# A three-layer feature-crossing tower: h in PSUM, 26 split tiles in place of 16, GpSimd making some of the low parts

**Trace summary.** One profiled execution on the slowest core, in us unless ns is written; L12 is line 12 of the kernel. 1 busy time (PEld: TensorE's weight loads), 2 busy tenths in 40 slices (PEclk: granted clock), 3 DMA queues, 4 the chain that ended last, 5 costly groups with the idle time before them and its releaser, 6 DMA issues.

```text
span 1352.7 us, 15351 instructions
## 1 busy us (share of the span) xinstructions
PE 1274.2 (94%) x3608; PEld 675.4 (50%) x3608; DVE 1233.7 (91%) x1066; ACT 611.0 (45%) x759; POOL 731.1 (54%) x613
## 2 busy tenths in 40 slices
PE   0499999999998999999999999999999999999998
PEld 0255555555554555555555555455555555555542
DVE  0599999999998999999999999899999999999950
ACT  1245444455443445544444555444455544444532
POOL 5425566655554665556566655356665555562210
PEclk9999999999999999999999999999999999999999
DMA  7885566665555665555566655456665555566100
GB/s 131 158 165 113 123 126 139 140 129 110 108 111 105 138 140 124 110 108 111 114 136 139 140 119 111 85 111 136 138 140 122 109 111 109 116 138 137 33 0 1
DMA packets 70283, 156.73 MB, mean 116 GB/s; under 512 B 47404, under 2 KB 58156, under 8 KB 62423
## 3 DMA queue, kind: packets, MB, share of 16 engines
q1 hardware_dynamic: 60022, 153.86, 54.5%
q0 software_dynamic: 10240, 2.64, 1.6%
HBM read 152.57 MB, written 3.87 MB: 116 GB/s over the span
## 4 chain that ended last, share of the span: by engine, by line
PE 50%; DVE 21%; issue 15%; ACT 9%; POOL 3%; DMA 2%; DVEq 0%; ACTq 0%; POOLq 0%; SPq 0%
PE ps_layer L614 47%; DVE z L526 18%; ACT h L426 6%; DVE z_lo L534 3%; PE ps_m L634 3%; ACT z_hi L412 3%; POOL emb L357 2%; DMA emb<-table,rows_now 2%; POOL fold L374 0%; DMA bases_sb<-bases 0%; POOL fold L369 0%; ACT w_hi L402 0%; ACT z L446 0%; DVEq L524 0%; DVEq L522 0%
## 5 line engine op out<-in xcount | busy, mean ns | idle before, releaser
L614 PE MATMUL ps_layer<-z,w_all 128*128 128x512 f32 (+1 forms) x1984 | 898.1, 594 | 54.3 <-DVE z L526 54.3
L526 DVE TENSOR_TENSOR z<-x_quad,h 128x1024 f32<-128x1024 f32 x640 | 775.6, 1259 | 11.5 <-ACT h L419 6.1
L614 PEld LDWEIGHTS ps_layer<-z,w_all 128*128 128x128 f32 (+1 forms) x1984 | 377.1, 190 | 431.7 <-issue 389.5
L412 ACT ACTIVATE z_hi<-z 128x1024 fp32r<-128x1024 f32 (+1 forms) x256 | 270.8, 1058 | 651.6 <-DVE z L526 624.6
L357 POOL DMA_INDIRECT emb<-table,rows_now x320 | 427.8, 1337 | 137.9 <-issue 111.8
L534 DVE TENSOR_TENSOR z_lo<-z,z_hi 128x1024 fp32r<-128x1024 f32 (+1 forms) x256 | 331.3, 1294 | 8.2 <-ACT z_hi L412 8.1
L614 PE MATMUL ps_layer<-z_hi,w_hi 128*128 128x512 f32 (+1 forms) x512 | 279.8, 546 | 19.6 <-DVE z_lo L534 18.0
L369 POOL TENSOR_TENSOR fold<-r 128x256 f32<-128x256 f32 x64 | 78.1, 1221 | 379.3 <-ACT r L472 345.0
L614 PE MATMUL ps_layer<-z_lo,w_hi 128*128 128x512 f32 (+1 forms) x512 | 203.1, 397 | 0.0
L614 PE MATMUL ps_layer<-z_hi,w_lo 128*128 128x512 f32 (+1 forms) x512 | 202.3, 395 | 0.0
L426 ACT ACTIVATE h<-ps_layer,bias 32x512 f32<-32x512 f32 x256 | 173.9, 679 | 4.0
(11 more groups left out here) (23 smaller groups left out, 119.4 us busy)
## 6 DMA issues: line engine op xcount, KB each, us to landing
x_quad<-x_rows SPq DMA_DIRECT2D x128, 640.0 KB, 13.7
x_shift<-x_rows SPq DMA_DIRECT2D x96, 546.0 KB
x_self<-x_rows SPq DMA_DIRECT2D x96, 78.0 KB
x_rows<-x_t SPq DMA_DIRECT2D x352, 10.0 KB, 1.4
emb<-table,rows_now POOLq DMA_INDIRECT x320
w_all<-w SPq DMA_DIRECT2D x12, 160.0 KB, 7.2
w_all<-w SPq DMA_DIRECT2D x4, 144.0 KB, 7.3
x_rows<-x_t SPq DMA_DIRECT2D x32, 8.0 KB, 1.4
```

Source lines behind the costliest of these rows:

```text
L412: nc.scalar.activation(z_hi[k][0:job.parts, 0:job.n, :], z[kind][k][0:job.parts, 0:job.n, :], ACT.Copy).then_inc(hi_made, 1)
L526: nc.vector.tensor_tensor(z[job.kind][k][0:rows, 0:job.n, :], x, h.rearrange("p (o n) -> p o n", o=1).broadcast_to([rows, job.n, CH]), ALU ...
L614: mm = nc.tensor.matmul(ps[bank][:], w[0:rows, at + t, :], v[0:rows, t, :], start=j is jobs[0] and t == 0 and p == 0, stop=j is jobs[-1] a ...
```

**Timings so far.**

| | before |
|---|---|
| time, median of 3 runs | 1357.77 us |
| profiled execution: time, span | 1354.55 us, 1352.7 us |
| granted TensorE clock, share of full | 0.999 |
| TensorE (PE) busy, matmuls | 1274.2 us, 94% |
| VectorE (DVE) busy | 1233.7 us, 91% |
| ScalarE (ACT) busy | 611.0 us, 45% |
| GpSimd (POOL) busy | 731.1 us, 54% |
| of that 320 gathers, mean | 427.8 us, 1337 ns |
| ScalarE, 256 high parts | 270.8 us, mean 1058 ns |

**Computes.**

```python
e = jnp.stack([tbl_f[ids[:, f]] for f in range(39)], axis=1)     # (1024, 39, 16)
h = e
for i, (W, b) in enumerate(zip(Ws, bs)):
    z = jnp.einsum('bfd,bgd->bfgd', e, h)
    cur = relu(jnp.einsum('bfgd,fgl->bld', z, Wr) + b)           # l = 128
    if i != 2:
        h, direct = cur[:, :64], cur[:, 64:]
    else:
        direct = cur
    outs.append(direct)
z = jnp.concatenate(outs, axis=1).sum(-1)                        # (1024, 256)
h = concatenate([z, dense_ctx], axis=1)
y = relu(relu(h @ W_top1 + b_top1) @ W_top2 + b_top2) @ W_top3
```

**Modification.** h goes from two SBUF pairs (h1, h2) to one pair of PSUM banks, used by both layers in turn. Tiles come in three kinds: N (fp32), S (split, product written to PSUM, low part by VectorE) and Q (split, product in SBUF, low part by GpSimd). Per chunk 26 tiles are split (12 S, 14 Q) and 21 not; before 16 and 31. Gathers have two buffers and are issued in two pieces among GpSimd's other work; its sum of layer 2 runs one chunk later. `dense` lies in x_quad, and the dense network uses freed banks.

```diff
-RING = (4, 4)
+NAT, DSPLIT, PSPLIT = range(3)
+KINDS = "NSQ"
+EARLY = 3
+RING = (4, 2, 4)
...
 GROUPS = {0: "N2 S2 N2 N1",
-          1: "N2 S2 N2 N2 S2" + " N2 N2 S2 N2 N2",
-          2: "N2 S2 N2 N2 S2" + " N2 S2 N2 S2 N2"}
+          1: "Q2 N2 S2 Q2 N2" + " Q2 N2 S2 Q2 N2",
+          2: "Q2 N2 S2 Q2 N2" + " S2 N2 Q2 S2 N2"}
...
-        h1, h2 = sb("h1", [P, 2, CH]), sb("h2", [P, 2, CH])
+        h = [pb("h_straight"), pb("h_turned")]
+        z_ps = ctx.enter_context(nc.psum_tensor("z_ps", [P, 2, CH], F32))
+        ps_m = [pb("ps_m"), ps[0], h[0], h[1]]
...
+        def z_of(job, c, q):
+            if job.kind == DSPLIT:
+                return z_ps[0:job.parts, 0:job.n, :]
+            z = z_nat if job.kind == NAT else z_pool
+            return z[ring(job, c, q)][0:job.parts, 0:job.n, :]
...
+            def split_lo(job, c, q):                       # GpSimd
+                wait_apart(pool, hi_made[PSPLIT], count(job, c))
+                nc.gpsimd.tensor_tensor(part(z_lo, job, c, q), z_of(job, c, q), part(z_hi, job, c, q).bitcast(F32),
+                                        ALU.subtract).then_inc(lo_made[PSPLIT], 1)
...
-                    sum_dims(0, sum01, r01, r01_made, r01_used, c)
-                    if not (last and q + 3 >= QS):
-                        gather(c + 3)
-                    sum_dims(1, sum2, r2, r2_made, r2_used, c)
+                    split_lo(lo1[0], c, q)
+                    split_lo(lo1[1], c, q)
+                    sum_dims(0, sum2, r2, r2_made, c + 1, r2_used, c)
+                    split_lo(lo1[2], c, q)
+                    split_lo(lo1[3], c, q)
+                    if more:
+                        gather_rows(c + 3, q + 3)
+                        gather(q + 3, 0, 6)
+                    split_lo(lo2[0], c, q)
+                    split_lo(lo2[1], c, q)
+                    sum_dims(1, sum01, r01, r01_made, c + 2, r01_used, c)
+                    split_lo(lo2[2], c, q)
+                    if more:
+                        gather(q + 3, 6, GATHERS)
...
+                    if not end:                            # ScalarE, in layer 2
+                        act.wait_ge(z_made[half2.kind], count(half2, c))
+                        relu_h(0, jobs0[-1], c)
+                    for j in splits2[4:]:
                         split_hi(j, c, q)
                     if not end:
+                        act.wait_ge(z_made[jobs2[-1].kind], count(jobs2[-1], c))
+                        relu_h_turned(0)
                         for j in early:
                             split_hi(j, c + 1, q + 1)
...
+                if job.kind == NAT:                        # VectorE, product
+                    dve.wait_ge(z_used[NAT], count(job, c))
+                elif job.kind == PSPLIT:
+                    dve.wait_ge(lo_made[PSPLIT], count(job, c))
+                else:
+                    dve.wait_ge(lo_made[DSPLIT], count(job, c))
+                nc.vector.tensor_tensor(z_of(job, c, q), x,
+                                        h.rearrange("p (o n) -> p o n", o=1).broadcast_to([job.parts, job.n, CH]),
                                         ALU.mult).then_inc(z_made[job.kind], 1)
```

More of the change, by code:

```diff
@@ L65, in layer_jobs @@
     for g in GROUPS[layer].split():
-        jobs.append(Job(layer, t, int(g[1]), "NS".index(g[0])))
+        jobs.append(Job(layer, t, int(g[1]), KINDS.index(g[0])))
         t += jobs[-1].n
@@ L77, in plan @@
     per = []
-    for kind in (NAT, SPLIT):
+    for kind in (NAT, DSPLIT, PSPLIT):
         n = 0
@@ L114, in cin_tower @@
         rows_all = sb("rows_all", [P, CHUNKS, GATHERS], I32)
-        rows_now = sb("rows_now", [P, GATHERS], I32)
-        emb = sb("emb", [P, GATHERS * D])
+        rows_now = [sb(f"rows_now{i}", [P, GATHERS], I32) for i in range(2)]
+        emb = [sb(f"emb{i}", [P, GATHERS * D]) for i in range(2)]
         x_t = sb("x_t", [P, MI * TB])
@@ L120, in cin_tower @@
         x_quad = [sb(f"x_quad{i}", [P, TX, CH]) for i in range(2)]
[L121 to L124, removed]
+        kinds = (NAT, DSPLIT, PSPLIT)
+        z_nat = [sb(f"z_nat{i}", [P, 2, CH]) for i in range(RING[NAT])]
+        z_pool = [sb(f"z_pool{i}", [P, 2, CH]) for i in range(RING[PSPLIT])]
+        z_hi, z_lo = [None] * 3, [None] * 3
+        for k in (DSPLIT, PSPLIT):
+            z_hi[k] = [sb(f"z_hi{k}_{i}", [P, 2, CH], F32R) for i in range(RING[k])]
+            z_lo[k] = [sb(f"z_lo{k}_{i}", [P, 2, CH], F32R) for i in range(RING[k])]
         r01 = sb("r01", [P, CH])
@@ L159, in cin_tower @@
         hid1 = [x_quad[0][:, s * 4:(s + 1) * 4, :] for s in range(2)]
-        hid2 = z[SPLIT]
-        h1, h2 = sb("h1", [P, 2, CH]), sb("h2", [P, 2, CH])
+        dense = x_quad[0][0:DENSE, 8:10, :].rearrange("p t n -> p (t n)")
+        hid2 = z_pool
         ps = [pb("ps_layer0"), pb("ps_layer1"), pb("ps_layer2")]
-        ps_m = [pb(f"ps_m{i}") for i in range(4)]
+        h = [pb("h_straight"), pb("h_turned")]
+        z_ps = ctx.enter_context(nc.psum_tensor("z_ps", [P, 2, CH], F32))
+        ps_m = [pb("ps_m"), ps[0], h[0], h[1]]
         ids_in = sem("ids_in")
@@ L176, in cin_tower @@
         rows_copied = sem("rows_copied")
-        emb_in = sem("emb_in")
+        emb_in = [sem(f"emb_in{i}") for i in range(2)]
         t_made = sem("t_made")
@@ L182, in cin_tower @@
         z_made = [sem(f"z_made{k}") for k in kinds]
-        hi_made = sem("hi_made")
-        lo_made = sem("lo_made")
+        hi_made = [sem(f"hi_made{k}") for k in kinds]
+        lo_made = [sem(f"lo_made{k}") for k in kinds]
         z_used = [sem(f"z_used{k}") for k in kinds]
@@ L189, in cin_tower @@
         r01_used = sem("r01_used")
+        r2_zero = sem("r2_zero")
         r2_made = sem("r2_made")
@@ L241, in x_rows, with part, top_bank @@
                            [[s * CH, n] for s, n in dims[:-1]] + [[1, run * CH]])
+        def z_of(job, c, q):
[3 more added lines that the diff above has]
+            return z[ring(job, c, q)][0:job.parts, 0:job.n, :]
+        def part(z, job, c, q):
+            return z[job.kind][ring(job, c, q)][0:job.parts, 0:job.n, :]
+        def top_bank(n):
+            return ps_m[n % 2] if n < TOP else ps_m[(n - TOP + 2) % 4]
         def x_tiles(j, q):
@@ L347, in _, with gather_rows, gather, sum_dims @@
             pool.wait_ge(rows_made, 1)
[L349 to L353, removed]
+            def gather_rows(c, q):
+                if not (type(c) is int and c < 2):
+                    wait_apart(pool, t_made, c - 1)
+                nc.gpsimd.tensor_copy(rows_now[q % 2][:], rows_all[:, bass.ds(c, 1), :].rearrange(
                     "p o m -> p (o m)")).then_inc(rows_copied, 1)
                 wait_apart(pool, rows_copied, c + 1)
-                for m in range(GATHERS):
+            def gather(q, first, end):
+                for m in range(first, end):
                     nc.gpsimd.indirect_dma_start(
-                        out=emb[:, m * D:(m + 1) * D], out_offset=None, in_=table,
-                        in_offset=bass.IndirectOffsetOnAxis(ap=rows_now[:, m:m + 1].bitcast(U32), axis=0),
-                    ).then_inc(emb_in, 16)
+                        out=emb[q % 2][:, m * D:(m + 1) * D], out_offset=None, in_=table,
+                        in_offset=bass.IndirectOffsetOnAxis(ap=rows_now[q % 2][:, m:m + 1].bitcast(U32), axis=0),
+                    ).then_inc(emb_in[q % 2], 16)
             for c in range(3):
-                gather(c)
-            def sum_dims(which, total, r, made, used, c):
-                wait_apart(pool, made, c + 2)
+                gather_rows(c, c)
+                gather(c, 0, GATHERS)
+            def split_lo(job, c, q):
+                wait_apart(pool, hi_made[PSPLIT], count(job, c))
+                nc.gpsimd.tensor_tensor(part(z_lo, job, c, q), z_of(job, c, q), part(z_hi, job, c, q).bitcast(F32),
+                                        ALU.subtract).then_inc(lo_made[PSPLIT], 1)
+            def sum_dims(which, total, r, made, made_before, used, c):
+                wait_apart(pool, made, made_before)
                 n, level = CH // 2, 0
                 nc.gpsimd.tensor_tensor(fold[:, 0:n], r[:, 0:n], r[:, n:2 * n], ALU.add).then_inc(used, 1)
-                wait_apart(pool, used, c + 2)
+                wait_apart(pool, used, made_before)
                 at = 0
@@ L380, in sum_dims @@
                 wait_apart(pool, folded, c * 6 + which * 3 + 3)
+            pool.wait_ge(r2_zero, 1)
+            lo1 = [j for j in jobs1 if j.kind == PSPLIT]
+            lo2 = [j for j in jobs2 if j.kind == PSPLIT]
             def body(i, last):
@@ L384, in body @@
                     c = i * QS + q
-                    sum_dims(0, sum01, r01, r01_made, r01_used, c)
-                    if not (last and q + 3 >= QS):
-                        gather(c + 3)
-                    sum_dims(1, sum2, r2, r2_made, r2_used, c)
+                    more = not (last and q + 3 >= QS)
+                    split_lo(lo1[0], c, q)
```

(98 more changed lines are left out.)

51 lines of the change are left out of this document (18 added, 33 removed).

**Forecast.** Three engines at 36 to 37 us per chunk, coupled in order, were taken as 37.8 us, 0.8 under 38.6; times 32, 26 us less, with small costs and gains at the ends: 1328 us, range 1270 to 1390.

**Effect.** The edit cost 7.5% of the run time.

| | before | after |
|---|---|---|
| time, median | 1356.78 us (4 runs) | 1458.24 us (4 runs, 1453.27 to 1459.38) |
| ratio to before | | 1.075, 95% interval 1.0727 to 1.0773 |
| profiled execution: time, span | 1354.55, 1352.7 us | 1453.27, 1451.5 us |
| mean granted TensorE clock | 0.999 | 0.984 |

The account below looks back on a forecast made before the run.

Parts of the forecast that it names:

- VectorE and GpSimd block each other when VectorE reads two SBUF operands: Per chunk on GpSimd: with h in PSUM, about 4 us of gathers and 4 us of folds come back.
- the forecast's sum for 16 split tiles: TensorE's needed work per chunk before the change, 37.8 us, expected to fall to 36.1 with ten more split tiles.
- The size of a low part on GpSimd: One GpSimd correction of 1,024 elements, estimated at 1.9 to 2.6 us, say 2.2; seven per chunk, 15.4 us.
- GpSimd's total: GpSimd per chunk: 15.4 us on top of 22.8 busy and some 5 of gaps, 43; about 36 after less blocking.
- Three engines at 36 to 37 us, coupled in order: Whole chunk: TensorE, VectorE and GpSimd nearly equally full, giving 37.8 us per chunk, 0.8 less than 38.6.
- a wait of TensorE, after the six gathers ahead of layer 2: Ahead of layer 2, TensorE waits for GpSimd's low part behind six gathers; counted within the 37.8 us chunk.
- The way named for a slower outcome: Only half the blocking goes, GpSimd needs about 40 us per chunk, kernel ends near 1,400 us; slower given 0.28.

**Why the prediction was wrong.**

The forecast was 1328 us, 2% faster; measured were 1458.24, 7.5% slower. Point by point:

That VectorE and GpSimd block each other when VectorE reads two SBUF operands, and that h in PSUM ends it: right, but for layer 0, which does not use h. Gathers went from 1.34 to 1.01 us, 128-element folds from 1.19 to 0.46. With h and split products in PSUM, two gather buffers and no low parts on GpSimd the kernel took 1323.13 us, 2.3% faster than before, with TensorE busy in all 37.86 us of a chunk (the forecast's sum for 16 split tiles had 37.8). On the blocking, the Trainium skill says in its page "SBUF — State Buffer", section "SBUF: two separate sides", that the port pair which the two share is an exclusive lock, held for a whole instruction. The trace agrees: a layer 0 product, which still reads two SBUF operands, took 3.40 us beside low parts of 2.36, and 1.22 when one operand was put into PSUM.

The size of a low part on GpSimd, 2.2 us as an estimate: about right, 2.36 undisturbed and 2.50 on average. The Trainium skill's "GPSIMD Engine Reference", section 3.1, gives 4497 ns for a two-input fp32 instruction of 2,048 elements; half of that, 2.25 us, is an estimate from that page, and the trace lies 0.1 us above it.

GpSimd's total, about 36 us per chunk: right (the terms as written add up to 35). The seven low parts took 17.4 us in place of 15.4, the rest came as reckoned. It is busy 32.2 us per chunk and has some 4.5 us of gaps behind its own instructions (146 us over 32 chunks), 36.7 in all; the rest it waits. A chunk of 41.6 us is not filled by it, nor by VectorE (37.4 us busy) or TensorE (37.0 of 41.59).

The step that failed is the last one: "Three engines at 36 to 37 us, coupled in order ... I take 37.8 us". It took the fullest engine's work plus about a microsecond for coupling. What sets a chunk is a ring that passes through four engines: h, VectorE's product, ScalarE's high part, GpSimd's low part, TensorE's contraction in fixed order, and the next h. The chunk took 41.62 us in the median: VectorE's stretch of layers 2 and 1 shrank from 32.88 to 30.74 us, as expected, but from its last layer 1 product to the next h and layer 2 product it took 10.88 us in place of 5.87.

The main cause is that the low parts made by GpSimd reach TensorE late: TensorE's matmuls waited 142.2 us for them in all. In a chunk of 41.59 us TensorE was busy for 36.97 and waited 4.6, each time for such a low part, 2.46 of it at the start of layer 1. With the low parts taken off GpSimd (and 16 tiles split, as before) TensorE had no wait in a chunk, and the kernel took 1323.13 us, 135 less. Two things make them late, and runs show both. They stand in one queue with gathers and folds: with four of ten gathers moved out from ahead of layer 1's first low part, into gaps of the same engine, the kernel took 1388.01 us, 70 less with the same work, and with them put between layer 1's low parts 1659.06, 201 more (part of that is a lower granted clock, 0.921 in the mean, behind waits of 7.4 us). And a low part takes GpSimd twice as long as VectorE: with GpSimd's low parts in layer 2 alone, where it idled 8.3 us ahead of the first, TensorE still waited 0.70 us for that one and 0.7 and 0.5 for the two others, and the kernel took 1387.82 us. ScalarE's order has a share of its own: it made the second bank of h ahead of a high part that VectorE waited 2.13 us for, and with the two exchanged a single run took 1417.94 us, 40 less. It still held where the low parts stood in layer 2 alone, so how much of what was left there is the length of a low part stays open. These sums overlap and were not run together, so they don't add up to shares.

The forecast did name a wait of TensorE, after the six gathers ahead of layer 2, and priced it within that microsecond. That wait came, 0.7 to 1.7 us. The larger one was behind the other four gathers: 2.46 us at the start of each layer 1.

The way named for a slower outcome, that half of the blocking stays, was not the one that came. Blocking does stay in layer 0, where VectorE loses 3.1 us per chunk (layer 0's two-tile products took 214 us in all, at 1.2 us each 115), in all about as much as the kernel lost. With one operand of layer 0's products put into PSUM a product took 1.22 us, and a single run of the kernel 1455.44: VectorE only waited longer for h, 157.6 us in all in place of 88.5.

**What to carry to other kernels.**

When work moves to a slower engine, add up the ring from one result to the next use of it (here h to h), and not only the work of each engine: an engine with enough time in total still sets the pace if its result comes late to an engine that works in order. Before putting a consumer's input on a queue that also has other duties, look at what stands ahead of it there, and put that work where the queue waits anyway. A stretched instruction of the same total as the loss need not be its cause: see whether the engine waits right behind it.

**What the runs showed that was not expected.**

VectorE was no slower for an operand in PSUM: products with h in PSUM took 1.21 us, with h in SBUF 1.26 on average, and started 1.13 us apart, where undisturbed ones started 1.16 apart before.

TensorE's granted clock fell at some of the longer waits. Behind the 2.46 us in which TensorE waited for GpSimd's low part up to 656.46, in windows of 2 us (span, busy of PE, PEld, DVE, ACT, POOL, then the granted clock):

```profile
654.00:656.00 2.00, 0.00 (x1) 0.00 (x0) 2.00 (x3) 1.85 (x3) 1.98 (x2) 1.00 0.84 184
656.00:658.00 2.00, 1.54 (x6) 1.30 (x7) 2.00 (x3) 1.02 (x1) 2.00 (x2) 0.93 0.86 178
658.00:660.00 2.00, 2.00 (x4) 0.87 (x4) 2.00 (x3) 0.79 (x2) 1.82 (x3) 0.50 1.49 301
660.00:662.00 2.00, 2.00 (x6) 1.10 (x5) 2.00 (x3) 1.33 (x2) 1.12 (x4) 0.72 0.25 47
```

0.50 is the lower of the two levels, 1.2 GHz. A group of four unsplit matmul records there (658.18) took 3.35 us in place of 1.88. From one of GpSimd's low parts in layer 2 to the same one of the next chunk it was 43.30 us (639.82 to 683.12), and then 41.61. The equal wait of 2.46 us up to 699.76 was followed by no fall. There were 11 falls between 100 and 1,300 us; the mean chunk (42.27 us) is 0.65 us above the median, by estimate some 20 of the 100 us lost. With the four gathers moved into the gaps the mean clock was 0.993, and mean and median chunk agree (39.87 and 39.85 us).
